# A routing stage that takes two batches a turn: the first norm folded into the scores, rows written in place, one chunk fewer

### What is the reference?

```python
h = x + xattn(layernorm(x), ctx)            # keys and values from ctx, 77 rows a batch
y = rms_norm(layernorm(h), norm_w)          # the two norms before the experts
scores = softmax(y @ Wg.T); rw, sel = top_k(scores, 2)
# for each expert e, the tokens of a batch that chose it, in order:
q = swish(xe @ Wq.T); k = swish(xe @ Wk[e].T); v = xe @ Wv[e].T; f = xe @ Wf[e].T
g = log_sigmoid(f) / 8;  slot = 1 - exp(g)
o = gsa_chunk(q, k, v, slot, g)             # recurrence with states hk, hv and a softmax over slots
out = sum over the 2 choices of rw * o
return h + rms_norm(out, gnorm_w) @ Wo.T
```

### What was edited?

The routing stage's turn now covers a pair of batches, four tiles, so there are 16 pairs instead of 32 batches, and most small operations work on four tiles at once. The layernorm ahead of the attention is no longer applied to `x`: TensorE transposes `x` itself from a second copy, `XS`, that is loaded from DRAM; the mean is taken out of the weight `M1` once, and the reciprocal deviation multiplies the scores. The second norm writes straight into the scattered row, without the copy from `YB`. The bias of the values enters as an additional row of the value matrix, and the ranks come from three matmuls accumulated in one bank. In a turn GpSimd first computes the deviations of the turn's own pair, then issues eight indirect scatters for the pair of three turns before, and then computes the second norm's factors for the pair of one turn before. Each partition now holds two neighbouring tokens of a batch, so that plain transfers of `x`, of the expert results and of the output move 2 KB runs where they moved 1 KB. The expert weights are scaled by the norm's weight on ScalarE in 16 pieces instead of 32. The chunk stage takes 135 chunks instead of 136.

```diff
...
+NCH = 2 * B * T // P + E - 1
...
+NG = B // 2
+TG = 2 * TPB
...
+                sp.dma_start(XS[:, u].rearrange("p (b t) d -> p b (t d)", b=2),
+                             x[bass.ds(m * 2 * T, 2 * T), :].rearrange("(b p t) d -> p b (t d)", b=2, t=TPB))\
+                    .then_inc(S[f"d_xs{u}"], 16)
+                for x2 in range(2):
+                    sp.dma_start(X1[:, bass.ds(m * TG + x2 * TPB, TPB), :],
+                                 x[bass.ds(m * 2 * T + x2 * T, T), :].rearrange("(p t) d -> p t d", t=TPB))\
+                        .then_inc(S[f"d_x{u}"], 16)
...
+            def pair(i, u):
+
+                def at(k):
+                    return i - k, (u + k) % 2, within(i, k, NG + k)
+
+                m, w, on = at(0)
+                if on:
...
+                    g.tensor_tensor(RS1[:, w, :], VE1[:, :], mhalf[:, :], ALU.pow).then_inc(S["rstd1"], 1)
+                m, w, on = at(3)
+                if on:
+                    wait(g, S["macc"], 2 * m)
+                    wait(g, S["rank_ps"], m - 1)
+                    wait(g, S["route"], 15 * m + 13)
+                    g.tensor_tensor(MACC[:, w, 1, :], MACC[:, w, 0, :], MASK[:, 0, 1, :], ALU.add).then_inc(S["macc"], 1)
+                m, w, on = at(2)
+                if on:
+                    wait(g, S[f"d_scat{w}"], 64 * (m - w))
+                    hold(g, S["turn"])
+                    g.tensor_copy(ROW[:, w, :, CB_:CN_ + 1], BNT[:, bass.ds(m * TG, TG), :]).then_inc(S["cbcn"], 1)
+                m, w, on = at(3)
+                if on:
+                    wait(g, S["route"], 15 * m + 4)
+                    hold(g, S["turn"])
+                    g.tensor_scalar(ROW[:, w, :, CE_], KEY[:, 0, :], -1.0, float(E), ALU.mult, ALU.add)\
+                        .then_inc(S["ce"], 1)
+                    wait(g, S["route"], 15 * m + 7)
+                    g.tensor_tensor(D21[:, bass.ds(m * TG, TG)], M2v[:, :], M1v[:, :], ALU.subtract)\
+                        .then_inc(S["d21"], 1)
+                    wait(g, S["cbcn"], m + 1)
+                    wait(g, S["ce"], m + 1)
+                    wait(g, S["idx"], m + 1)
+                    for x2 in range(2):
+                        wait(g, S["y"], 2 * m + 1 + x2)
+                        wait(g, S["rowq"], 2 * m + 1 + x2)
+                        hold(g, S["turn"])
+                        for k in range(2):
+                            for t in range(TPB):
+                                j = x2 * TPB + t
+                                g.indirect_dma_start(rows_d, bass.IndirectOffsetOnAxis(
+                                    ap=IDX[:, w, k * TG + j:k * TG + j + 1], axis=0), ROW[:, w, j, :], None)\
+                                    .then_inc(S[f"d_scat{w}"], 16)
+                    wait(g, S["macc"], 2 * m + 1)
+                    wait(g, S["rank_ps"], m)
+                    g.tensor_tensor(MACC[:, 1 - w, 0, :], MACC[:, w, 1, :], MASK[:, 1, 1, :], ALU.add)\
+                        .then_inc(S["macc"], 1)
+                m, w, on = at(1)
+                if on:
+                    wait(g, S["y"], 2 * m - 2)
                     wait(g, S["stat2"], m + 1)
-                    wait(g, S["y"], 2 * m - 2)
-                    hold(g, S["turn_pool"])
-                    g.tensor_scalar(VE2[:, v, :], MV2[:, v, :, 1], 1.0 + EPS, EPS * EPS, ALU.mult, ALU.add)\
+                    hold(g, S["turn"])
...
-                    wait(g, S["y"], 2 * m + 2)
...
-                        for t in range(TPB):
...
+            turns(g, 0, 6, NG, NG + 3, pair)
...
+            def pair(i, u):
+
+                def at(k):
+                    return i - k, (u + k) % 2, within(i, k, NG + k)
+
+                m, w, on = at(4)
+                if on:
+                    wait(pe, S["route"], 15 * m + 13)
+                    wait(pe, S["macc"], 2 * m + 1)
+                    wait(pe, S["rowq"], 2 * m + 1)
+                    pos = ps[:, 5, 0:TG * E].rearrange("p (b t e) -> p b t e", b=2, t=TPB)
+                    mm(pos, ones[:, :], MACC[:, w].unsqueeze(2).broadcast_to([P, 2, TPB, E]), start=True, stop=True)
+                    mm(pos, triS[:, :], MASK[:, :, 1:3, :], start=False, stop=True, skip_group_check=True)
+                    mm(pos[:, :, 1, :], triM[:, :], MASK[:, :, 0, :], start=False, stop=True, skip_group_check=True)\
+                        .then_inc(S["rank_ps"], 1)
+                m, w, on = at(3)
+                if on:
+                    wait(pe, S["rowq"], 2 * m)
...
+                    for t in range(TPB):
+                        for k in range(KT):
+                            last = tr(ps[:, 4, (t * KT + k) * P:(t * KT + k + 1) * P],
+                                      XS[:, w, t, k * P:(k + 1) * P])
                     last.then_inc(S["xnT_ps"], 1)
...
+            act.wait_ge(S["m1c"], 2)
+            hold(act, S["turn"])
+            for k in range(KT):
+                A(M1[:, k, :], ps[:, 0, k * D:(k + 1) * D], ACT.Identity, bias=MSN[:, k:k + 1]).then_inc(S["m1"], 1)
...
+                def normed(m, w, x2):
+                    wait(act, S[f"d_scat{w}"], 64 * (m - w))
+                    wait(act, S["comb"], 2 * m + 2)
+                    hold(act, S["turn"])
+                    for t in range(TPB):
+                        j = x2 * TPB + t
+                        last = A(ROW[:, w, j, 0:D], X1[:, bass.ds(m * TG + j, 1), :].rearrange("p a d -> p (a d)"),
+                                 ACT.Identity, bias=MB2[:, w, j:j + 1], scale=CO2[:, w, j:j + 1])
+                    last.then_inc(S["y"], 1)
...
-                        last = A(XN[:, t, :], X1[:, bass.ds(m * TPB + t, 1), :].rearrange("p a d -> p (a d)"),
-                                 ACT.Identity, bias=MB1[:, u, t:t + 1], scale=RS1[:, u, t:t + 1])
-                    last.then_inc(S["xn"], 1)
...
-                    A(ROW[:, u, :, 0:D], YB[:, :, :], ACT.Copy).then_inc(S["y"], 1)
...
+                m, w, on = at(2)
+                if on:
+                    normed(m, w, 0)
+                    normed(m, w, 1)
...
+            turns(act, 0, 6, NG, NG + 3, pair)
...
+                    wait(dve, S["attn_ps"], 2 * m + 2 - x2)
+                    for t in range(TPB):
+                        j = x2 * TPB + t
+                        last = V.scalar_tensor_tensor(out=x1_of(m, j), in0=ps[:, bank, t * D:(t + 1) * D],
+                                                      scalar=RI[:, j:j + 1], in1=x1_of(m, j), op0=ALU.mult, op1=ALU.add)
+                    last.then_inc(S["x1"], 1)
+
+                def bn1(m, w, x2):
...
+                if on:
+                    routed(m, 1)
                     V.tensor_tensor(EQ1[:, :, :], lg, bc(M1v[:, :], E), ALU.is_equal).then_inc(S["route"], 1)
-                x1(1)
-                if a4:
-                    wait(dve, S["route"], r * 13 + 2)
+                m, w, on = at(1)
+                if on:
+                    wait(dve, S["p"], m + 1)
+                    V.tensor_reduce(PR[:, :, K], PR[:, :, 0:K], AX, ALU.add).then_inc(S["sump"], 1)
...
+                    hold(dve, S["turn"])
+                    for j in range(TG):
+                        last = V.bn_aggr(MV1[:, w, j, :], BN1[:, j, :])
+                    last.then_inc(S["stat1"], 1)
+                m, w, on = at(3)
+                if on:
+                    routed(m, 10)
+                    V.tensor_tensor(SEL[:, 1], wrev[:, :, :], bc(KEY[:, 1, :], E), ALU.is_equal).then_inc(S["route"], 1)
+                    routed(m, 11)
+                    wait(dve, S["rank_ps"], m)
+                    wait(dve, S["macc"], 2 * m)
+                    V.tensor_tensor(MASK[:, :, 0:3:2, :], SEL[:, 0].rearrange("p (b t) e -> p b t e", b=2),
+                                    SEL[:, 1].rearrange("p (b t) e -> p b t e", b=2), ALU.add).then_inc(S["route"], 1)
+                    rowq(m, w, 0, "a")
+                    routed(m, 12)
+                    V.tensor_tensor(MASK[:, :, 1, :], MASK[:, :, 0, :], MASK[:, :, 2, :], ALU.add).then_inc(S["route"], 1)
+                m, w, on = at(0)
+                if on:
+                    wait(dve, S["rstd1"], m + 1)
+                    wait(dve, S["kq"], m + 1)
+                    wait(dve, S["soft"], 3 * m)
+                    wait(dve, S["s_ps"], 2 * m + 2)
+                    for j in range(TG):
+                        last = V.scalar_tensor_tensor(out=SS[:, j, :], in0=ps[:, 3, j * K:(j + 1) * K],
+                                                      scalar=RS1[:, w, j:j + 1], in1=KQ[:, w, 2, j // TPB, :],
+                                                      op0=ALU.mult, op1=ALU.add)
+                    last.then_inc(S["soft"], 1)
...
-                if a1:
-                    wait(dve, S["p"], b + 3)
-                    V.tensor_reduce(SUM[:, u, :], PR[:, :, :], AX, ALU.add).then_inc(S["sump"], 1)
-                if a4:
-                    wait(dve, S["route"], r * 13 + 12)
...
```

(254 more changed lines are left out.)

559 lines of the change are left out of this document (213 added, 346 removed).

### What does the profiler show before the change?

One profiled execution on the slowest core, in us unless ns is written; L12 is line 12 of the kernel. 1 busy time (PEld: TensorE's weight loads), 2 busy tenths in 40 slices (PEclk: granted clock), 3 DMA queues, 4 the chain that ended last, 5 costly groups with the idle time before them and its releaser, 6 DMA issues.

```text
span 1791.8 us, 48198 instructions
## 1 busy us (share of the span) xinstructions
PE 1653.9 (92%) x12212; PEld 1345.1 (75%) x12213; DVE 1306.0 (73%) x4015; ACT 1096.5 (61%) x2684; POOL 868.0 (48%) x2104
## 2 busy tenths in 40 slices
PE   5888888729999999999999999999999999999688
PEld 4666666517888888888888888888888887888566
DVE  2687878747777777777777777777777777777587
ACT  1677777616666666666666666666666666666354
POOL 1466666614444544454445444544454444445333
PEclk7999999959999999999999999999999999999899
DMA  5343434431111111111111111111111111111198
GB/s 174 126 145 137 144 137 144 168 112 40 45 36 44 44 43 37 44 44 42 38 44 44 41 38 44 44 41 39 44 44 41 39 44 44 35 44 44 44 284 256
DMA packets 85646, 136.27 MB, mean 76 GB/s; under 512 B 18160, under 2 KB 52592, under 8 KB 85616
## 3 DMA queue, kind: packets, MB, share of 16 engines
q1 hardware_dynamic: 59056, 69.58, 13.4%
q0 software_dynamic: 16768, 51.66, 7.7%
q10 hardware_dynamic: 9792, 14.68, 2.3%
HBM read 71.63 MB, written 64.26 MB: 76 GB/s over the span
## 4 chain that ended last, share of the span: by engine, by line
PE 86%; issue 4%; ACT 3%; DVE 3%; DMA 1%; SPq 0%; DVEq 0%; POOL 0%; ACTq 0%; POOLq 0%
PE ps L498 14%; PE ps L727 13%; PE ps L678 8%; PE ps L697 6%; PE ps L718 6%; PE ps L662 5%; PE ps L715 5%; PE ps L653 4%; PE ps L585 4%; PE ps L694 4%; PE ps L704 4%; PE ps L670 3%; PE ps L706 3%; PE ps L560 2%; PE ps L551 2%
## 5 line engine op out<-in xcount | busy, mean ns | idle before, releaser
L727 PE MATMUL ps<-W,XT 128*128 x544 | 265.1, 610 | 1.0 <-ACT XT L864 0.9
L426 POOL TENSOR_TENSOR FAC<-EF 128x2 f32<-128x2 f32 x136 | 26.9, 198 | 410.5 <-ACT EF L872 410.5
L450 POOL DMA_INDIRECT exp_d<-OV,IDO x136 | 148.5, 1092 | 102.2 <-issue 89.0
L858 ACT ACTIVATE SG<-LS 128x256 f32<-128x256 f32 x136 | 56.7, 417 | 202.3 <-DVE LS L1260 202.3
L397 POOL DMA_INDIRECT rows_d<-ROW,IDX x128 | 126.3, 987 | 96.7 <-DVE IDX L1111 61.4
L1243 DVE SCALAR_TENSOR_TENSOR ST<-SP_,CONT,ps 64x256 f32<-64x256 f32 x272 | 130.5, 480 | 53.1 <-PE ps L653 48.7
L678 PE MATMUL ps<-W,XT 128*128 x544 | 154.6, 407 | 0.0
L718 PE MATMUL ps<-KV,TM 128*128 128x64 f32 x1088 | 152.2, 263 | 0.0
L697 PE MATMUL ps<-SIN,AM 128*128 128x64 f32 x1088 | 151.5, 262 | 0.0
L886 ACT ACTIVATE SP_<-ST,FAC 128x256 f32<-128x256 f32 x272 | 123.4, 500 | 37.7 <-PE ps L718 37.5
L718 PEld LDWEIGHTS ps<-KV,TM 128*128 128x128 f32 x1088 | 144.3, 193 | 0.0
(11 more groups left out here) (218 smaller groups left out, 4761.2 us busy)
## 6 DMA issues: line engine op xcount, KB each, us to landing
X<-rows_d SPq DMA_DIRECT2D x136, 258.0 KB, 2.6
W<-exp_d SPq DMA_DIRECT2D x64, 256.0 KB, 3.8
X<-in_x SPq DMA_DIRECT2D x32, 256.0 KB, 2.9
out<-W ACTq DMA_DIRECT2D x32, 256.0 KB, 4.4
W<-in_wfkvT ACTq DMA_DIRECT2D x4, 1536.0 KB, 6.7
rows_d<-PADR SPq DMA_DIRECT2D x16, 258.0 KB, 2.3
CTX<-in_ctxT SPq DMA_DIRECT2D x32, 77.0 KB, 2.6
exp_d<-OV,IDO POOLq DMA_INDIRECT x136, 2.7
```

The source lines that it names most:

```text
L450: g.indirect_dma_start(exp_d, bass.IndirectOffsetOnAxis(ap=IDO[:, w, :], axis=0), OV[:, w, :], None).then_inc(S[f"d_o{w}"], 16)
L727: last = mm(ps[:, 6, :], XT[:, w, k, :], W[:, k, bass.ds(e * (3 * D), 2 * D)], start=(k == 0), stop=(k == KT - 1))
```

### How fast was the old version?

| | before |
|---|---|
| median of 3 runs | 1793.94 us (1793.86 to 1794.04) |
| profiled execution, own time | 1793.86 us |
| span in its trace | 1791.8 us |
| TensorE (PE) busy | 1653.9 us, 92% |
| VectorE (DVE) busy | 1306.0 us, 73% |
| ScalarE (ACT) busy | 1096.5 us, 61% |
| GpSimd (POOL) busy | 868.0 us, 48% |
| chain that ended last | PE 86%, issue 4%, ACT 3%, DVE 3%, DMA 1% |

### What happened to the run time?

The edit saved 1.7% of the run time.

The changed kernel takes 1763.14 us (median of 4 runs, 1760.85 to 1763.39) where the kernel before took 1793.90. The ratio is 0.9828, with a 95% interval of 0.9811 to 0.9845: faster by 30.8 us. The forecast was 1746 us, between 1724 and 1772. Beside the runs further down the kernel before took 1793.0 to 1795.1 us, so differences between them are good to about 1 us.

The account below looks back on a forecast made before the run. The prediction took a GpSimd loop of 18.0 us a pair to bound the routing stage. Savings of 30 us from pairs, 7 fill and drain, 9.4 one chunk, at most 2 last stage: together 48, giving 1746 us, between 1724 and 1772.

Parts of the forecast that it names:

- The loop on GpSimd: Routing stage: index, wait, eight scatters, norm factors, next deviation and DVE's scores to index follow one another, 17 to 18.5 us a pair.
- its terms: Routing loop per pair: wait 1.9 us, eight scatters 9.7, second norm's factors 1.7, next deviation 1.1, DVE to next index 3.5.
- The loop alone taken as the period of every turn: Routing stage: GpSimd's loop taken as the new period, 18.0 us; 16 pairs save 1.9 us each, 30 us.
- The shorter fill and drain some 7 us more: Start and end of the routing stage's pipeline: shorter, saving some 7 us, an estimate.
- One chunk fewer: Chunk stage: dropping one chunk takes away 9.4 us.
- The last stage: Last stage: engines stay nearly full, and longer runs in its transfers give at most 2 us.

### Why was the prediction right in kind and too large in size?

The change is faster mainly because a pair of batches now takes 18.6 us in the routing stage where two batches took 19.9, and because that stage has its first pair's last index 13.5 us earlier. With a new wait of 11.7 us at its end, that stage gives 18.9 of the 31.0 us between the two spans, the chunk stage 10.1 and the last stage 2.0. The forecast was a gain of 48 us, 37 of them in the routing stage.

- **The loop on GpSimd, taken as 18.0 us a pair: right.** The prediction said that the last index, eight scatters, two sets of norm factors, the scores and the next index follow one another. Turns of the changed kernel without a wait of 2 us or more for landing take 17.5 to 18.0 us from index to index, but for the last, which takes 16.6. One more power of 1.04 us in that loop, added to the kernel with its loads of `x` held back, took it from 1751.44 to 1764.32 us, 0.9 us a turn; in the changed kernel it cost only 5.5 us in all, since there it stood in part where ScalarE waited for landing anyway. The sum came out closer than its terms: in one turn of the kernel with late loads, 1.2 us from the index to the first scatter instead of 1.9, 10.0 us of scatters instead of 9.7, 3.6 us for both sets of factors instead of 2.8, and 3.0 us on DVE instead of 3.5.
- **The loop alone taken as the period of every turn: wrong, by 0.6 us on average.** The normalized rows are now written straight into the buffer that an earlier pair's scatters still read, so ScalarE waits for their landing, a term that the sum left out. In 8 turns of the changed kernel it did, 26.3 us in all; the six of these turns with waits of 2 us or more took 18.9 to 21.0 us. In seven of the eight the scatters landed late because 1 MB of loads of `x` was issued on top of them or right behind them. With these loads held back by a few microseconds the waits fell to 3.2 us, the mean turn to 17.9 us, and the kernel to 1751.44 us, 11.7 us less. The eighth wait, 4.6 us, came with stores of padding rows in the place of the loads; no run moved those.
- **"The shorter fill and drain some 7 us more": too small for the fill, wrong at the end of the stage.** The fill alone gave 13.5 us, up to the first pair's last index; why so much is not shown. Up to the last index of all, the routing stage gained 30.5 us. But the prediction tacitly let the chunk table follow that index, as it had before (0.3 us). In the changed kernel the table needs running counts that GpSimd adds up behind the last eight scatters, and DVE sat idle for 11.7 us. With that one addition moved ahead of the scatters the kernel took 1746.95 us, 16.2 us less: the table followed the last index 11.2 us sooner, and that index itself came 5.7 us earlier, mainly by shorter turns.
- **One chunk fewer, 9.4 us: right.** 135 chunks alone in the kernel before saved 9.4 us.
- **The last stage, at most 2 us: right in size.** It gave 2.0 us, though the plain transfers' runs are twice as long. Its engines were nearly full before: from 1720 to 1780 us PE was busy for 93% of the time and the DMA engines for 96%. No run took the longer runs alone.

So the routing stage fell 18 us short of its forecast, and two waits that the change made stand behind that: one for the landing of the scatters, one behind their issue. Each was shown by a run that takes it away. These runs gave back 11.7 and 16.2 us, together more than the 17 us that the whole forecast was off. So part of the two errors was offset by the larger fill, and that was luck. What the kernel gains with both taken away was not measured.

On what the scatter's record tells, the Trainium skill (Perfetto Trace Analysis, section "DMA Instruction — SWDGE (GPSIMD)") says that the profiler's end of such an instruction is the end of descriptor generation, not of the movement. The trace agrees: a scatter whose record ended at 169.88 us let ScalarE go on at 174.38 us.

On the collision, the Trainium skill (DMA: Bandwidth & Descriptors, section "SWDGE vs HWDGE vs iDMA") says that transfers of the two kinds of issuers stand in different queues of each DMA engine, which serves them in turn. This fits the run with late loads, where the waits for landing fell from 26.3 to 3.2 us; how the engines shared their time was not measured here.

### What carries over to other kernels?

When one engine issues scatters in its own order, look at every small operation that stands behind them: its consumers wait for the whole block, here for 11.7 us in the last turn, where nothing else fills the time. A buffer that is written in place has the landing of its last transfer as a new wait, and here a large prefetch issued at that moment lengthened it; issue the prefetch a few microseconds later where its data have that much slack. When adding cost to test a loop, look for a second wait that ends at about the same time, since that one can hide the addition.

### What the hardware did that was not expected

TensorE's granted clock, which was 1.00 in the middle of the routing stage before, is 0.85 and 0.89 in two stretches of 70 us there in the changed kernel. In two neighbouring short stretches of the changed kernel (busy us of PE, PEld, DVE, ACT, POOL; granted clock; DMA share; GB/s):

```profile
168.00:176.00 8.00, 2.97 (x16) 2.37 (x16) 2.84 (x13) 3.42 (x7) 5.37 (x13) 0.78 0.71 245
176.00:182.00 6.00, 6.00 (x22) 5.17 (x22) 3.72 (x12) 1.99 (x4) 1.62 (x2) 0.50 0.05 19
```

PE had been idle for 5.0 us while ScalarE waited for a landing. Then it worked without a break at 0.50, the lower level of 1.2 GHz, and the `q` projection took 3.7 us where it takes 2.0 at the full level. This did not set the turn: in the kernel with its loads held back, a turn that began with this projection at a granted clock of 0.50 (3.7 us) took 17.7 us from index to index, and the next one, which began with it at 1.00 (2.0 us), took 18.0.
